# Five engine programs put into a block instead of being emitted one after the other

**Trace summary.** How to read it: one execution, slowest core, us unless ns; L and a number is a source line. 1 busy time by engine, 2 the same in 40 slices (tenths; PEclk the granted TensorE clock), 3 DMA queues, 4 the chain that set the end, 5 groups by cost and what they waited for, 6 DMA issues and landing times.

```text
span 105.3 us, 1310 instructions
## 1 busy us (share of the span) xinstructions
PE 102.1 (97%) x478; PEld 84.5 (80%) x478; DVE 54.8 (52%) x99; ACT 58.8 (56%) x104; POOL 1.4 (1%) x7
## 2 busy tenths in 40 slices
PE   6999999999999999999999999999999999999991
PEld 5578888888888888888888888888888888888990
DVE  0678789755589770273228652246225920127951
ACT  4258998996689652444449480444446740440431
POOL 5000000000000000000000000000000000000000
PEclk9999999999999999999999999999999999999999
DMA  2989999000000000005000000004100000002205
GB/s 81 251 255 283 281 364 369 12 6 0 0 0 3 3 0 0 6 0 199 0 0 0 0 0 0 0 0 151 54 0 0 0 0 0 0 0 103 102 0 199
DMA packets 5192, 7.17 MB, mean 68 GB/s; under 512 B 834, under 2 KB 3138, under 8 KB 5186
## 3 DMA queue, kind: packets, MB, share of 16 engines
q1 hardware_dynamic: 4864, 6.82, 19.6%
q10 hardware_dynamic: 290, 0.26, 0.7%
q0 software_dynamic: 32, 0.00, 0.0%
HBM read 4.99 MB, written 2.10 MB: 67 GB/s over the span
## 4 chain that ended last, share of the span: by engine, by line
PE 97%; DVE 0%; issue 0%
PE y_ps L628 13%; PE y_ps L627 13%; PE y_ps L626 13%; PE a_ps L611 12%; PE a_ps L608 12%; PE a_ps L605 12%; PE z_ps L655 3%; PE z_ps L651 3%; PE z_ps L650 3%; PE a_ps L559 2%; PE a_ps L589 1%; PE a_ps L584 1%; PE z_ps L545 1%; PE a_ps L587 1%; PE a_ps L549 1%; PE z_ps L547 1%
## 5 line engine op out<-in xcount | busy, mean ns | idle before, releaser
L422 DVE TENSOR_TENSOR h_lo<-h_full,h_hi 128x512 fp32r<-128x512 f32 x32 | 22.1, 691 | 38.6 <-ACT h_full L312 38.4
L311 ACT ACTIVATE h_hi<-a_ps,b_col 128x512 fp32r<-128x512 f32 x32 | 22.1, 692 | 33.1 <-PE a_ps L611 32.0
L626 PE MATMUL y_ps<-h_hi,v_lo 128*128 128x512 f32 x60 | 23.3, 389 | 0.0
L627 PE MATMUL y_ps<-h_hi,v_hi 128*128 128x512 f32 x60 | 23.3, 389 | 0.0
L628 PE MATMUL y_ps<-h_lo,v_hi 128*128 128x512 f32 x60 | 23.3, 389 | 0.0
L312 ACT ACTIVATE h_full<-a_ps,b_col 128x512 f32<-128x512 f32 x32 | 22.0, 688 | 0.0
L605 PE MATMUL a_ps<-x_hi,w_hi 128*128 128x512 f32 x56 | 21.8, 389 | 0.0
L608 PE MATMUL a_ps<-x_lo,w_hi 128*128 128x512 f32 x56 | 21.8, 389 | 0.0
L611 PE MATMUL a_ps<-x_hi,w_lo 128*128 128x512 f32 x56 | 21.8, 389 | 0.0
L626 PEld LDWEIGHTS y_ps<-h_hi,v_lo 128*128 128x128 f32 x60 | 11.3, 188 | 2.4
L627 PEld LDWEIGHTS y_ps<-h_hi,v_hi 128*128 128x128 f32 x60 | 11.3, 188 | 2.4
(11 more groups left out here) (81 smaller groups left out, 87.2 us busy)
## 6 DMA issues: line engine op xcount, KB each, us to landing
x_raw<-xw SPq DMA_DIRECT2D x7, 256.0 KB, 4.9
out<-o_sb SPq DMA_DIRECT2D x6, 256.0 KB, 2.1
ex_raw<-expert_w SPq DMA_DIRECT2D x2, 384.0 KB, 5.0
w_raw<-xw SPq DMA_DIRECT2D x4, 128.0 KB, 3.0
w_raw<-xw SPq DMA_DIRECT2D x2, 256.0 KB, 4.1
w_raw<-xw SPq DMA_DIRECT2D x2, 192.0 KB, 4.0
w_raw<-xw SPq DMA_DIRECT2D x1, 384.0 KB, 4.7
x_raw<-xw SPq DMA_DIRECT2D x2, 128.0 KB, 2.3
```

The lines of the kernel that those rows point to most:

```text
L311: nc.scalar.activation(h_hi[:, s % H_SLOTS], a_ps[s % A_BANKS][:], ACT.Gelu, bias=b1_col[:, j:j + 1])
L422: nc.vector.tensor_tensor(h_lo[:, n], h_full[:, n], h_hi[:, n].bitcast(F32), ALU.subtract).then_inc(h_ready, 1)
L626: nc.tensor.matmul(y_ps[c][:], v_lo[:, b, j, out_cols], h_hi[:, n], start=(j == 0), stop=False)
L627: nc.tensor.matmul(y_ps[c][:], v_hi[:, b, j, out_cols], h_hi[:, n], start=False, stop=False)
```

**Starting point.**

| what | value |
|---|---|
| time, median of 3 runs | 106.78 us (106.6 to 107.12) |
| profiled execution: its time | 106.6 us |
| profiled execution: its span | 105.3 us |
| PE busy | 102.1 us, 97% |
| ScalarE busy | 58.8 us, 56% |
| VectorE busy | 54.8 us, 52% |
| GpSimd busy | 1.4 us, 1% |
| granted TensorE clock | full speed in all 40 slices |

**Computes.**

```python
h = gelu(x @ W1 + b1)                                   # 256 -> 1024
y = concat([h @ W2 + b2, h @ We[idx] + be[idx]], -1)    # 1024 -> 192 + 64
x = x + y
x = x + (x @ weight[idx].T + bias[idx])                 # 256 -> 256
```

**Patch.** A block object is opened within the same stack of contexts, after the tensors and semaphores are made. Each program becomes a function that the block's decorator for its engine takes: it opens a body of its own for that engine and emits the program into it. The five calls at the end are dropped. Opening the block means that each engine goes from the common code into its own body by a jump; when the stack is left, the block is closed before the semaphores and tensors are given back, and closing it brings the engines together behind their bodies. The text of the five programs is the same.

```diff
@@ -201,7 +201,10 @@
-        def sync_program(sp):
+        block = ctx.enter_context(nc.Block())
+
+        @block.sync
+        def _(sp):
             def load_w1(n):
@@ -276,14 +279,16 @@
-        def gpsimd_program(pool):
+        @block.gpsimd
+        def _(pool):
             pool.dma_start(b1_col[:], b1).then_inc(b1_in, 16)
...
-        def scalar_program(act):
+        @block.scalar
+        def _(act):
...
-        def vector_program(dve):
+        @block.vector
+        def _(dve):
...
-        def tensor_program(pe):
+        @block.tensor
+        def _(pe):
...
@@ -708,12 +715,6 @@
-        sync_program(nc.sync)
-        gpsimd_program(nc.gpsimd)
-        scalar_program(nc.scalar)
-        vector_program(nc.vector)
-        tensor_program(nc.tensor)
-
```

**Outcome.** The edit cost 0.65% of the run time.

The kernel with the block takes 107.45 us (median of 16 runs, 107.23 to 107.85) against 106.79 us (median of 16 runs of the kernel before): a ratio of 1.0065, 95% interval 1.0048 to 1.0083, or 0.66 us (0.51 to 0.89 us). Two more executions that are listed with these took 107.43 and 108.02 us. The profiled execution took 107.21 us with a span of 105.4 us: time minus span is 1.8 us (105.4 from 107.21), where the profiled execution before had 1.3 us. By the medians over all executions the span goes from 105.4 to 105.7 us, and the time beyond it from 1.4 to 1.8 us. So a good half of the loss isn't in the span.

A forecast was written before the change was run, and what follows sets the result against it. The prediction took TensorE to bound the kernel, at 97% of the chain that ended last. Meeting 0.29 us, as much again for emptying and SP's jumps, and start jump 0.1 to 0.3 us gave 0.7 to 0.9 us: 107.7 us, range 106.8 to 109.3.

The forecast's parts named there:

- sum of 0.7 to 0.9 us: Added time at both ends: 0.29 us meeting, as much again for emptying and SP's jumps, 0.1 to 0.3 us start jump.
- The change acts only at the two ends: Where the five programs enter and leave the block; no instruction, tile or wait of TensorE's chain is touched, the middle stays.
- A jump at the start for 0.1 to 0.3 us: At the start every engine jumps from the common code into its own part, delaying everything behind by 0.1 to 0.3 us.
- A meeting at the end at the price of the one at the start, 0.29 us: Behind SP's wait for the stores, all five engines meet; priced like the start's meeting, 0.46 to 0.75 us, so 0.29 us.
- As much again, 0.29 us, for emptying and the jumps of SP: At the end SP, coming last, empties its pipeline and jumps on the path, another 0.29 us; early engines do it off-path.
- Behind the end of the span: Execution's 1.3 us beyond its span (106.6 against 105.3 us): the meeting might fall into it, leaving the time at 106.8 us.
- A code fetch thrown away by a jump, 1.1 us on top with a chance of one in three: At a jump, discarded fetched code adds one fetch wait of about 1.1 us, giving 108.7 us or more; chance a third.

**Why the prediction was right, and where its sum was not.**

The forecast was 107.7 us, slower by 0.9%, with 106.8 to 109.3 us. The kernel took 107.45 us, slower by 0.65% (0.48 to 0.83%). The direction and the range held, and the forecast stood at the top of its own sum of 0.7 to 0.9 us. The main cause: in the kernel with the block all five engines reach their ends only behind the last landing of a store, and from that landing to the end of everything it then takes 2.371 us instead of 1.487 us. When the block, its jumps and its meeting were kept and only SP's two waits for the stores were put behind the block, the kernel took 106.8 us, as before (106.83 us in the same session).

- "The change acts only at the two ends": held. TensorE's busy time is 101.9 against 102.1 us, and the page shows the same granted clock in both. All of the cost that the traces show is at the end.
- A jump at the start for 0.1 to 0.3 us: failed. The first load is issued at 0.75 us in both kernels and the first warm-up multiplication starts at 0.79 us in both. Only the jump at the end left a mark.
- A meeting at the end at the price of the one at the start, 0.29 us: held. With a meeting alone, and no block, the program ended 0.269 us later behind the last landing.
- As much again, 0.29 us, for emptying and the jumps of SP: about twice too large. The emptying of SP took 13 ns, that of the others was over before the last landing, and the jump with its wait is worth 0.15 us, the difference between one trace of the kernel with the block and one of a kernel with a bare meeting. Their median times don't show it (107.45 and 107.61 us).
- Behind the end of the span: missed, and it is the largest term, 0.466 us. The forecast read the 1.3 us beyond the span only as a place into which the meeting might vanish; with the block it grew to 1.8 us. In it a closing part runs that no line of the kernel stands for, and it ends later when all engines end late. Before the change four engines ran out early, and the first four updates of semaphore 2 in the closing part were over 1.4 us before the last store had landed; now they start behind it. That these four are the ones of the four early engines is a reading of their number and time. With no block and no meeting, only the four other engines made to wait for the stores too, everything ended 0.546 us later.
- A code fetch thrown away by a jump, 1.1 us on top with a chance of one in three: didn't come. The instruction queue moved the same four packets in both kernels, the last of them at 99.6 us before and 99.3 us after, far from the jumps. The 1.1 us was no wait either: it is how long that packet took before the change, and meanwhile TensorE's multiplications went on 0.12 us apart. The Trainium skill, "Runtime: NRT & Kernel Launch", section "Instruction fetch mechanics", says that a taken branch stalls on a fetch if its target lies outside the window of pages already held. No run here shows such a stall: with the block there is no packet more, and SP goes on 0.16 us after its recorded jump.

The estimate of 0.7 to 0.9 us for the sum met the 0.884 us that the traces show at the end by luck: two terms too large and one missing, 0.27 + 0.15 + 0.47 = 0.89 us. The measured medians differ by less, 0.66 us, with 0.89 us at the edge of the interval. The rest lies in when the last store lands, and so in the start: in the profiled execution after, TensorE's last multiplication began 0.27 us earlier (102.41 against 102.68 us), and all of that lead is there at 10 us. The first real multiplication began 0.18 us earlier, but its start doesn't settle the matter. In the kernel without a block whose four other engines wait for the stores too, it began at 3.86 us, 0.11 us earlier than before, and the last one 0.13 us later, at 102.81 us. Two rates show why. In that kernel two multiplications of 128x256 start 0.213 us apart from 4.21 to 5.27 us, and 0.117 us apart from about 5.4 us on:

```profile
4.85 0.63 PE L559 MATMUL a_ps<-x_hi,w_hi 128*128 128x256 f32 x2
5.27 0.68 PE L559 MATMUL a_ps<-x_hi,w_lo 128*128 128x256 f32 x4
```

256 columns in 0.213 us are 1.2 GHz, the lower of TensorE's two clock levels (an estimate from these rows; this execution's page has no line for the granted clock). The kernel before is at 0.117 us from 4.27 us on. The page shows full speed from the first slice there, but its warm-up multiplications of 512 columns start 0.427 us apart, 1.2 GHz again, and later ones 0.227 us. How long this slow start lasts doesn't go with the block: the last multiplication began at 102.68, 102.38 and 102.81 us in the three traces without a block, and at 102.41, 102.80 and 102.44 us in the three with one. Spans of the kernel before, in 25 runs, go from 105.0 to 106.1 us. Whether a part of the missing 0.2 us belongs to the change stays open.

The Trainium skill, in the same page, section "The ~15µs preamble/postamble breakdown", describes, for the barrier ahead of a kernel, a serpentine over the five engines on the sync-barrier semaphore with 44 ns a hop. The closing part looks alike: behind the last landing of the kernel before, updates 5 to 9 of semaphore 2 follow each other by 44, 38, 34 and 48 ns. With the block, the first four updates stand behind the last landing too, and the first of them comes 0.330 us after the program's last instruction. Which engine makes which of these updates isn't shown, and why those 0.330 us are needed isn't either.

**What to carry to other kernels.**

Let only the engine that waits for the last stores be late: every meeting of engines, at the close of a block or by hand, belongs ahead of that wait. Here that order made a block free (106.8 us), while the same block with the wait inside cost 0.66 us. And compare time with span, not spans alone: a loss can lie behind the last instruction that the profile's page counts.

**What was not expected of the hardware.**

- Engines that merely end late cost 0.5 us without any work: with waits for the stores added to the four other engines, and nothing else, everything ended 0.546 us later by the trace, and the time was 0.6% longer (107.54 against 106.83 us by the medians).
- A jump into the engine's own body at the start left no mark: the first issues are the same to 0.01 us. The jump of SP at the end, with the wait on it, was worth 0.15 us by one trace of each kernel.
- A first meeting behind the last landing costs 0.27 us within the span and 0.47 us beyond it, a second one right behind the block 0.33 and 0.09 us.
